# Second norm's tiles 0 to 12 of an expert FFN kernel: parts in 16 bits, transposed by DMA, the last product in 16 bits one item later

### What is the reference?

```python
def layernorm(x):                       # no gain, no bias, eps 1e-5
    return (x - mean(x)) / sqrt(var(x) + eps)

def expert(h, token_ids, ctx):          # ctx: 4 x 512 x 512
    e = min(clip(token_ids, 0, 24999) // 6250, 3)
    g = silu(einsum('bsd,fd->bsf', h, ctx[e]))
    u = einsum('bsd,fd->bsf', h, ctx[e])
    return einsum('bsf,df->bsd', g * u, ctx[e])

def ffn(h, weight, bias):
    alpha = mean(abs(weight), axis=1, keepdims=True)
    bw = where(weight >= 0, 1.0, -1.0) * alpha
    return einsum('bsi,oi->bso', h, bw) + bias

x = x + expert(layernorm(x), token_ids, ctx)
x = x + ffn(layernorm(x), weight, bias)
```

### What was edited?

For tiles 0 to 12 the second norm no longer goes through TensorE's transposes. ScalarE multiplies h2 by the power (now of rows scaled by 1/2048: the power's variance is multiplied by 2048^-2 and alpha is divided by 2048) and writes it as a 16-bit float, `parts[...][:, 0:D]`. VectorE writes the remainder as a second 16-bit float. SyncE starts one DMA transpose of both, 128 x 1024 elements of 2 bytes, 256 KB, into `partsT`; two buffers of each alternate, in the place of the first expert's raw matrix. The last product of a tile is eight 16-bit matmuls of 512 columns against signs in 16 bits, and runs one item later, between hT(i+1) and y(i-1). `scale_normed` no longer multiplies by the power. The signs in 16 bits are made at items 3 and 4, the fp32r signs for tiles 13 to 15 at items 7 and 8. Tiles 13 to 15 keep the transposes on TensorE and the fp32r product.

```diff
--- before.py
+++ after.py
@@ -35,11 +35,13 @@
 HALF = NC // 2
 LAG = E + 1
 LAST_ITEM, LAST_TILE = NI - 1, NT - 1
+BY_DMA = NT - 3
+UNIT = 2048.0
 
 
 def xattn_ffn(nc, x, token_ids, ctx_t, weight, weight_t, bias, out):
     f32, f32r, f16 = mybir.dt.float32, mybir.dt.float32r, mybir.dt.float16
-    i32, i16 = mybir.dt.int32, mybir.dt.int16
+    i32, i16, u16 = mybir.dt.int32, mybir.dt.int16, mybir.dt.uint16
     ALU, ACT, AX = mybir.AluOpType, mybir.ActivationFunctionType, mybir.AxisListType
 
     ctx = ExitStack()
@@ -130,6 +132,9 @@
         gT_hi, gT_lo = sb("gT_hi", [P, D], f32r), sb("gT_lo", [P, D], f32r)
         h2T_hi, h2T_lo = sb("h2T_hi", [P, D], f32r), sb("h2T_lo", [P, D], f32r)
         scaled = sb("scaled", [P, D])
+        parts = [raw[:, 0, n].bitcast(f16) for n in (0, 1)]
+        partsT = [raw[:, 0, n].bitcast(f16) for n in (2, 3)]
+        half_sign16 = raw[:, 1, 0:2].bitcast(f16).rearrange("p a (b d) -> p (a b) d", b=2)
         out_rows = [sb("out_rows0", [P, D]), sb("out_rows1", [P, D])]
 
 
...
@@ -173,8 +181,9 @@
 
 
         PREPS = {2: 3}
-        SIGNS = 3
         FIRST_HALF, SECOND_HALF = range(KD // 2), range(KD // 2, KD)
+        SIGNS = {3: FIRST_HALF, 4: SECOND_HALF}
+        SIGNS_TAIL = {7: FIRST_HALF, 8: SECOND_HALF}
         COL_HALVES = (slice(0, D // 2), slice(D // 2, D))
         prep_order = [(w, k) for w in range(E) for k in range(KD)]
         prep_no = {wk: n for n, wk in enumerate(prep_order)}
@@ -227,6 +236,13 @@
                 sp.dma_start(alpha_dram.rearrange("(b p) -> p b", p=P), row_abs[:]).then_inc(s_alpha_dram, 16)
             sp.wait_ge(s_alpha_dram, 16)
             sp.dma_start(alpha2[:], alpha_dram.partition_broadcast(P)).then_inc(s_alpha, 16)
+            for j in range(BY_DMA):
+
+                sp.wait_ge(s_part_hi, j + 1)
+                sp.wait_ge(s_part_lo, j + 1)
+                at_least(sp, s_m, j - 1)
+                sp.dma_start_transpose(partsT[j % 2].bitcast(u16).rearrange("p (b t) -> p b t", t=P),
+                                       parts[j % 2].bitcast(u16)).then_inc(s_partsT[j % 2], 16)
             for half in range(2):
                 sp.wait_ge(s_scattered[half], 16 * (NT // 2))
 
@@ -261,10 +277,11 @@
                     in_offset=bass.IndirectOffsetOnAxis(ap=token_of[:, j:j + 1], axis=0))\
                     .then_inc(s_rows[j], 16)
 
-            def power(j, mv, var, rs, s_stats, s_var, s_rs):
+            def power(j, mv, var, rs, s_stats, s_var, s_rs, unit=1.0):
 
                 pool.wait_ge(s_stats, j + 1)
-                g.tensor_scalar(var[:, j:j + 1], mv[:, j, 1:2], EPS, None, ALU.add).then_inc(s_var, 1)
+                g.tensor_scalar(var[:, j:j + 1], mv[:, j, 1:2], EPS, unit ** -2, ALU.add, ALU.mult)\
+                 .then_inc(s_var, 1)
                 pool.wait_ge(s_var, j + 1)
                 g.tensor_tensor(rs[:, j:j + 1], var[:, j:j + 1], minus_half[:], ALU.pow).then_inc(s_rs, 1)
 
@@ -279,7 +296,7 @@
 
             def constants2(j):
 
-                power(j, mv2, var2, rs2, s_stats2, s_var2, s_rs2)
+                power(j, mv2, var2, rs2, s_stats2, s_var2, s_rs2, UNIT)
 
             def add_bias(j):
 
@@ -367,23 +384,34 @@
                 at_least(act, s_gT_ps, i + 1)
                 a.activation(hi[:], ps_gT[:], ACT.Copy).then_inc(s_gT_hi, 1)
 
+            def make_part_hi(j):
+
+                if j >= 2:
+                    act.wait_ge(s_partsT[j % 2], 16 * (j // 2))
+                act.wait_ge(s_rs2, j + 1)
+                act.wait_ge(s_h2, j + 1)
+                a.activation(parts[j % 2][:, 0:D], h2[:], ACT.Identity, scale=rs2[:, j:j + 1]).then_inc(s_part_hi, 1)
+
             def make_h2T_hi(j):
-                at_least(act, s_h2T_ps, j + 1)
+                act.wait_ge(s_h2T_ps, j - BY_DMA + 1)
                 at_least(act, s_m, j)
                 a.activation(h2T_hi[:], ps_h2T[:], ACT.Copy).then_inc(s_h2T_hi, 1)
 
             def norm2(j):
                 act.wait_ge(s_stats2, j + 1)
-                at_least(act, s_h2T_ps, j)
+                if j <= BY_DMA:
+                    at_least(act, s_part_lo, j)
+                else:
+                    act.wait_ge(s_h2T_ps, j - BY_DMA)
                 a.activation(h2[:], tile_of(xs, j), ACT.Identity, bias=mv2[:, j, 0:1], scale=-1.0).then_inc(s_h2, 1)
 
             def body(i):
+                if has(i - LAG, BY_DMA):
+                    make_part_hi(i - LAG)
                 if has(i, NI):
                     make_silu(i)
                 if has(i + 1, NI):
                     make_hT_hi(i + 1)
-                if has(i - LAG, NT):
-                    make_h2T_hi(i - LAG)
                 if i in PREPS:
                     prep_hi(PREPS[i])
                 if has(i + 2, NI):
...
@@ -579,10 +607,24 @@
                 dve.wait_ge(s_bn2, j + 1)
                 v.bn_aggr(mv2[:, j], bn2[:, j]).then_inc(s_stats2, 1)
 
-            def scale(j, ps=ps_m):
+            def make_part_lo(j):
+
+                if j >= 2:
+                    dve.wait_ge(s_partsT[j % 2], 16 * (j // 2))
+                dve.wait_ge(s_part_hi, j + 1)
+                v.scalar_tensor_tensor(parts[j % 2][:, D:], h2[:], rs2[:, j:j + 1], parts[j % 2][:, 0:D],
+                                       ALU.mult, ALU.subtract).then_inc(s_part_lo, 1)
+
+            def scale_normed(j):
 
                 if j == 0:
                     dve.wait_ge(s_alpha, 16)
+                dve.wait_ge(s_m, j + 1)
+                at_least(dve, s_out, j)
+                v.tensor_tensor(scaled[:], ps_m[:], alpha2[:], ALU.mult).then_inc(s_scaled, 1)
+
+            def scale(j, ps=ps_m):
+
                 dve.wait_ge(s_m, j + 1)
                 at_least(dve, s_out, j)
                 dve.wait_ge(s_rs2, j + 1)
@@ -606,19 +648,23 @@
 
                 next_tile = load(dve, item_tile, i + 3, NT - 1) if has(i + 3, NI) else None
                 prev_tile = load(dve, item_tile, i - 1, NT - 1) if has(i - 1, NI) else None
-                if has(i - LAG - 1, NT):
-                    scale(i - LAG - 1)
+                if has(i - LAG, BY_DMA):
+                    make_part_lo(i - LAG)
                 if has(i, NI):
                     gate(i)
                 if has(i + 1, NI):
                     rest(h_lo(i + 1), ps_hT, h_hi(i + 1), s_hT_hi, s_hT_lo, i + 1)
-                if has(i - LAG, NT):
-                    rest(h2T_lo, ps_h2T, h2T_hi, s_h2T_hi, s_h2T_lo, i - LAG)
+                if has(i - LAG - 1, NT):
+                    scale_normed(i - LAG - 1)
                 if i in PREPS:
                     prep_lo(PREPS[i])
-                if i == SIGNS:
+                if i in SIGNS:
                     dve.wait_ge(s_wt_raw, 16)
-                    for k in range(KD):
+                    for k in SIGNS[i]:
+                        v.tensor_scalar(half_sign16[:, k], wt_raw[:, k], 0.0, -0.5, ALU.is_lt, ALU.add)\
+                         .then_inc(s_sign16, 1)
+                if i in SIGNS_TAIL:
+                    for k in SIGNS_TAIL[i]:
                         v.tensor_scalar(half_sign[:, k], wt_raw[:, k], 0.0, -0.5, ALU.is_lt, ALU.add)\
                          .then_inc(s_sign, 1)
                 if has(i + 3, NI):
...
@@ -718,8 +764,8 @@
                 transpose(ps_hT, lambda b: h[:, b * P:(b + 1) * P]).then_inc(s_hT_ps, 1)
 
             def transpose2(j):
-                at_least(pe, s_h2, j + 1)
-                at_least(pe, s_h2T_lo, j)
+                pe.wait_ge(s_h2, j + 1)
+                at_least(pe, s_h2T_lo, j - BY_DMA)
                 transpose(ps_h2T, lambda b: h2[:, b * P:(b + 1) * P]).then_inc(s_h2T_ps, 1)
 
             def by_hi(ps, hi, ct, expert, start=False, stop=False, cols=slice(0, D), prepared=None):
@@ -785,10 +831,23 @@
                 return last
 
             def start_product3(j):
+                if j == BY_DMA:
+                    pe.wait_ge(s_sign, KD)
+                pe.wait_ge(s_h2T_lo, j - BY_DMA + 1)
+                pe.wait_ge(s_scaled, j)
+
+            def product3_parts(j):
+
                 if j == 0:
-                    pe.wait_ge(s_sign, KD)
-                at_least(pe, s_h2T_lo, j + 1)
+                    pe.wait_ge(s_sign16, KD)
+                pe.wait_ge(s_partsT[j % 2], 16 * (j // 2 + 1))
                 at_least(pe, s_scaled, j)
+                for part in range(2):
+                    for k in range(KD):
+                        block = partsT[j % 2][:, part * D + k * P:part * D + (k + 1) * P]
+                        last = t.matmul(ps_m[:], block, half_sign16[:, k], start=(part == 0 and k == 0),
+                                        stop=(part == 1 and k == KD - 1))
+                last.then_inc(s_m, 1)
 
             def expert_of(i):
                 return e_first[i] if i in e_first else load(pe, item_expert, i, E - 1)
@@ -798,18 +857,11 @@
                 e_now = expert_of(i)
                 e_prev = expert_of(i - 1) if has(i - 1, NI) else None
                 product1(i, e_now)
```

(41 more changed lines are left out.)

### Where does the old version spend its time?

The page is one execution under the profiler, slowest core; times in us unless marked ns, Lnnn a source line. Parts: engine busy times, 40 slices in busy tenths (PEclk is TensorE's granted clock), DMA queues, the critical chain, the costliest instruction groups (busy, mean ns, idle before and its releaser), DMA issues.

```text
span 184.3 us, 3184 instructions
## 1 busy us (share of the span) xinstructions
PE 171.9 (93%) x867; PEld 136.6 (74%) x867; DVE 122.6 (66%) x249; ACT 79.2 (43%) x135; POOL 106.9 (58%) x168
## 2 busy tenths in 40 slices
PE   5999999799999999999999999999999999999940
PEld 1436686588878778888888888888888888889840
DVE  4888885986756567484948575756667464729770
ACT  5464648637361615244444424242425253323400
POOL 4277677852245656738383938374665748145682
PEclk9999999999999999999999999999999999999997
DMA  4959998740001101010101010101101010100112
GB/s 100 356 136 341 373 399 319 203 115 4 0 2 57 52 10 57 0 57 4 57 0 57 4 57 2 59 10 51 52 9 57 0 57 0 60 0 0 59 57 114
DMA packets 6703, 15.41 MB, mean 84 GB/s; under 512 B 1312, under 2 KB 1312, under 8 KB 6688
## 3 DMA queue, kind: packets, MB, share of 16 engines
q0 software_dynamic: 2560, 8.39, 13.2%
q1 hardware_dynamic: 4128, 6.83, 10.4%
HBM read 11.02 MB, written 4.20 MB: 83 GB/s over the span
## 4 chain that ended last, share of the span: by engine, by line
PE 80%; DVE 6%; DMA 3%; issue 3%; POOL 2%; ACT 2%; DVEq 1%; POOLq 1%; ACTq 0%
PE ps_z L731 17%; PE ps_y L731 17%; PE ps_z L738 9%; PE ps_y L738 8%; PE ps_m L783 7%; PE ps_m L784 7%; PE ps_hT L712 4%; PE ps_gT L712 4%; PE ps_h2T L712 3%; DMA xs<-in_x,token_of 2%; POOL out_rows L298 1%; DVE bn L559 1%; PE ps_m L731 1%; DMA tid<-in_token_ids 1%; POOL out_rows_dram L303 1%
## 5 line engine op out<-in xcount | busy, mean ns | idle before, releaser
L267 POOL TENSOR_SCALAR var<-mv 128x1 f32<-128x1 f32 x35 | 8.3, 237 | 53.2 <-DVE mv L580 49.1
L596 DVE SCALAR_TENSOR_TENSOR gu<-ps_z,rs_in,silu 128x512 f32<-128x512 f32 x18 | 13.5, 751 | 30.4 <-ACT silu L360 29.2
L360 ACT ACTIVATE silu<-ps_z,rs_in 128x512 f32<-128x512 f32 x18 | 12.4, 687 | 33.2 <-PE ps_z L738 31.1
L783 PE MATMUL ps_m<-half_sign,h2T_hi 128*128 128x512 f32 x56 | 23.2, 414 | 0.2
L259 POOL DMA_INDIRECT xs<-in_x,token_of x16 | 17.2, 1075 | 9.2 <-DVE token_of L512 5.2
L269 POOL TENSOR_TENSOR rs<-var,minus_half 128x1 f32<-128x1 f32 x35 | 20.5, 587 | 2.9
L784 PE MATMUL ps_m<-half_sign,h2T_lo 128*128 128x512 f32 x56 | 22.0, 393 | 0.0
L731 PE MATMUL ps_y<-ct_hi,gT_hi 128*128 x72 | 21.2, 416 | 0.6 <-ACT gT_hi L368 0.3
L731 PE MATMUL ps_z<-ct_hi,hT_hi 128*128 x72 | 20.1, 402 | 1.3 <-issue 0.9
L368 ACT ACTIVATE gT_hi<-ps_gT 128x512 fp32r<-128x512 f32 x18 | 10.7, 595 | 24.0 <-PE ps_gT L712 24.0
L298 POOL TENSOR_TENSOR out_rows<-xs,scaled 128x512 f32<-128x512 f32 x15 | 19.3, 1284 | 1.2 <-issue 1.1
(11 more groups left out here) (150 smaller groups left out, 322.9 us busy)
## 6 DMA issues: line engine op xcount, KB each, us to landing
raw<-in_ctx_t SPq DMA_DIRECT2D x4, 1024.0 KB, 8.3
w_raw<-in_weight SPq DMA_DIRECT2D x1, 1024.0 KB, 13.2
wt_raw<-in_weight_t SPq DMA_DIRECT2D x1, 1024.0 KB, 16.1
xs<-in_x,token_of POOLq DMA_INDIRECT x16, 5.4
bias_bc<-in_bias SPq DMA_DIRECT2D x1, 256.0 KB, 16.8
alpha<-alpha_dram SPq DMA_DIRECT2D x1, 256.0 KB, 4.5
out_rows_dram<-out_rows,token_of POOLq DMA_INDIRECT x15, 2.9
tid<-in_token_ids SPq DMA_DIRECT2D x1, 8.0 KB, 1.6
```

What stands on the lines that cost most here:

```text
L596: v.scalar_tensor_tensor(gu[:], z_bank(i)[:], rs1_in[:, i:i + 1], silu[:], ALU.mult, ALU.mult)\
L783: t.matmul(ps[:, cols], hi[:, blk], sign, start=(k == 0), stop=False)
```

### How long did it take before?

| | |
|---|---|
| time, median of 3 | 185.93 us (185.91 to 186.5) |
| the profiled execution: its own time | 186.49 us |
| its span in the trace, first to last instruction | 184.3 us |
| granted TensorE clock, mean | 0.993 of full |
| busy: TensorE, VectorE, ScalarE, GpSimd | 171.9, 122.6, 79.2, 106.9 us |
| chain that ended last: TensorE, VectorE | 80%, 6% of the span |
| matmuls of the last product, ps_m, first 56 + 56 (L783, L784) | 23.2 + 22.0 us busy |

### What was expected?

TensorE was taken to bound the stage, without a gap at 8.68 us per item. From 185.93 us, 4.7 for transposes and 1.3 for 16-bit operands were subtracted, giving 179.9; predicted 180.0 us, range 178.0 to 187.0.

### Faster or slower?

The edit saved 3.7% of the run time.

The changed kernel takes 179.31 us (median of 4 runs, 178.91 to 179.77), the kernel before 185.94 us beside it. The ratio is 0.963, 95% interval 0.961 to 0.965: 6.6 us faster. The span went from 184.3 to 177.6 us.

A forecast was written before the change was run, and what follows sets the result against it.

The forecast's parts named there:

- TensorE bounds the stage, and the other engines have idle time: In the changed stage TensorE repeats every 8.68 us without a gap; VectorE, ScalarE and GpSimd idle in each item.
- The transposes are worth 0.36 us per item, 4.7 us: Removing the four h2 transposes of tiles 0 to 12 from TensorE saves 13 x 0.36 = 4.7 us.
- 16 bits take off 0.1 us per item: 16-bit operands in the last product's eight matmuls save an estimated 0.1 us per item, 1.3 us in all.
- the sum: Predicted time of the whole kernel: 185.93 - 4.7 - 1.3 = 179.9 us.
- The two terms: Savings on TensorE for tiles 0 to 12: 4.7 us from removed transposes, 1.3 us from 16-bit operands.
- The DMA transpose is free if it lands in time: The 256 KB transpose per item costs nothing if landed within 7.5 us; a nearest-size transfer took 4.5 us.
- The other side: DMA transpose lands late, say 10 us: item 9.45 us, about 195 us in all; slower kernel given chance 0.22.
- the rule: With a late DMA transpose, the item is half of 8.9 us plus the landing: (8.9 + 10) / 2 = 9.45 us.
- The new place of the product: The last product moves in front of y; no other TensorE work is added, and no gain was counted.

### Why was the prediction right?

The forecast was 180.0 us; the kernel took 179.31. The main cause of the 6.6 us is that the second norm's transposes of 13 tiles left TensorE, which works without a gap through these items: with four transposes per item put back the kernel took 184.32 us, 5.0 more than without. The 16-bit product is the smaller part: alone it made the kernel before 1.4 us faster (184.62 us). Together 6.4 of the 6.6 us.

- **TensorE bounds the stage, and the other engines have idle time.** Right. The item went from 8.67 or 8.68 to 8.12 us without a gap in either, and it is 8.55 with the transposes added. The forecast pointed to rows of TensorE alone for the idle time of the others. The window of one item before shows it (us, then busy of PE, PEld, DVE, ACT and POOL, granted clock, DMA share, GB/s): VectorE works 5.62 us, ScalarE 3.59 and GpSimd 5.34 of 8.67.

```profile
97.01:105.68 8.67, 8.67 (x45) 7.24 (x44) 5.62 (x11) 3.59 (x7) 5.34 (x9) 1.00 0.08 32
```

- **The transposes are worth 0.36 us per item, 4.7 us.** Right in kind, too small: 0.43 us per item, 5.6 us in 13. The 0.36 was the distance from the first transpose of h2 to the first matmul of y. The trace before shows what is wrong with that reading: the hT transposes took 0.36 us from start to start in the early items, where an fp32r product followed them, and 0.44 where the transposes of h2 did. The group of transposes that is followed by fp32r looks 0.08 us shorter than it is. Comparing a stretch with and without them shows 0.44: hT and y took 3.19 us without h2T (44.20 to 47.39) and hT, h2T and y 3.65 (103.44 to 107.09), of which 0.02 is y itself. The rows of the trace before:

```profile
44.20 0.60 PE L712 MATMUL ps_hT<-ident,h 128*128 128x128 f32 x4
44.56 1.16 PE L731 MATMUL ps_y<-ct_hi,gT_hi 128*128 x4
...
47.39 0.60 PE L712 MATMUL ps_gT<-ident,gu 128*128 128x128 f32 x4
...
103.44 0.60 PE L712 MATMUL ps_hT<-ident,h 128*128 128x128 f32 x4
103.88 0.60 PE L712 MATMUL ps_h2T<-ident,h 128*128 128x128 f32 x4
...
107.09 0.60 PE L712 MATMUL ps_gT<-ident,gu 128*128 128x128 f32 x4
```

- **16 bits take off 0.1 us per item.** Right: 0.13 us per item in the run with that alone, 8.67 to 8.54. The step between matmuls of 512 columns fell from 0.23 to 0.216 us, 0.014 x 8 = 0.11. The Trainium skill, in "TensorE: Matmul & The Clock Gate", section "Wait — 56ns, not 53.3ns?", gives 215.7 ns for 512 columns at full clock; the trace agrees with 0.216 us.
- **What the sum left out.** The two terms as measured make 13 x 0.55 = 7.2 us, more than the 6.6 that came. In its trace the changed kernel loses 1.8 us against even items in three places: 0.6 us in the item ahead of the first new product (6.99 us, where 6.37 went before it), 0.7 us in the item of that product (8.78 us), where TensorE waits 0.5 us for the first DMA transpose, and 0.5 us in one later item (8.61 instead of 8.12 us). The kernel before loses 0.9 us in its first items with a product (9.14, 9.02 and 8.77 us for 8.67), so 0.9 us net is given back. The first transpose landed after 5.4 us, beside the 256 KB load of alpha that had just been issued on the same queue. With the transposes put back the last two losses are absent (items of 8.55 to 8.59 us), which is why that run lies 5.0 us above the changed kernel and not 5.6; with a second DMA transpose per tile the later one is there again, in the same item (8.63 us). The profile puts part of it down to "issue"; its cause was not tried and stays open. The net gain of the stage in the traces is then 6.2 us of 6.7; the other 0.5 us is there ahead of it, where TensorE does the same in both kernels (z of one item starts at 34.94 us before and at 34.45 after). That the forecast came within 0.7 us is in part luck: both terms were a little too small, 6.0 us in all against 7.2, and the losses were missing.
- **The DMA transpose is free if it lands in time.** Right, and the deadline was nearly right. The forecast allowed 7.5 us; the trace shows 6.9. From the start of the residual (y added to the tile) to the issue went 4.4 us (96.05 to 100.49), not 4.1, of which 0.14 is the remainder's pass on VectorE (0.89 us, not 0.75); 0.4 us from the end of y to the next residual (111.90 to 112.31) was left out; two items are 16.24 us, not 16.4; and product and y took 4.5 us (107.42 to 111.90), not 4.8. The landing was 3.0 us, shorter than the 4.5 us of the plain 256 KB load that stood in for it. With two transposes per tile, landed after 4.9 us, the time stayed (179.65 us).
- **The other side: a late transpose at 10 us gives 9.45 us per item, 195 us.** It did not come, but the run with five transposes per tile tests the rule. They landed in 8.5 to 11.0 us, and TensorE waited 2.5 to 4.8 us in every second item. For two items the rule gives 8.9 us of other work plus the landing, 8.9 + 11.0 = 19.9 us; measured were 23.2 (15.05 + 8.1), of which 2.8 are the clock, which the rule knows nothing of: behind that wait of 3.97 us it was granted at half, and product and y took 2.8 us more. Without them 20.4 us are left, so the rule holds to 0.5 us. Over the six waits the clock cost 11.9 us, and the time was 211.77 us (one run).
- **The new place of the product.** The forecast gave it nothing. Right: two runs with both the transposes and 16 bits on TensorE, one with the product in the new place and one in the old, have items of 8.55 and 8.54 us.

### What carries over to other kernels?

Where an engine works without a gap, what leaves it is worth its full time, and the slack of the others can be given away: here a pass of 0.89 us on VectorE and 256 KB of DMA per item cost nothing. Read the worth of a group by whole periods with and without it, not from its first instruction to its neighbour's, since a change of kind of matmul moves the starts. Put a transfer on the path only with its deadline worked out: from issue to first use was 6.9 us, a landing after 4.9 us cost nothing, and landings after 9.6 to 11.0 us cost 20.0 us of waits and 12.5 us more, 11.9 of it through the clock. Look at the first use by itself: there the transfer took 5.4 us instead of 3.0, and TensorE waited 0.5 us.

### What did the runs show of the hardware?

- A DMA transpose of 128 x 1024 elements of 2 bytes from SBUF to SBUF landed 3.0 us after its issue in the median (the first 5.4 us); SyncE's queue was held for 1.23 us by most that were issued alone, and for 1.33 us by most further ones in a row. Five in a row landed in 8.5 to 11.0 us, 1.4 to 2.0 us for each further one ((8.5 - 3.0) / 4 to (11.0 - 3.0) / 4), 131 to 190 GB/s as an estimate from these. In 3.04 us in which nothing but these transposes moved (126.87 to 129.91, with five in a row) the record has 229 GB/s and the share of the DMA engines at 1.11. The Trainium skill, in "Advanced Engine Details and Errata", section "X-Bar Transpose (TRN2)", expects 350 to 400 GB/s; this stream stayed below, at 229 GB/s. Why some groups of five took longer than others was not tried.
- A change of kind of operand moves the starts of matmuls: from start to start the first four fp32r matmuls took 0.92 us behind fp32r (z before, 100.69 to 101.61), 1.01 us behind transposes (z after, 104.14 to 105.15) and 1.10 us behind the 16-bit product (y after, 108.96 to 110.06).
- A 16-bit matmul of 512 columns takes only 6% less of TensorE than one in fp32r (0.216 against 0.23 us), though its weight load is half as long (98 against 188 ns): either load is shorter than the step and overlaps the matmuls.
